# Adjacency counts by one-hot matmuls: two static edge tiles a window in a ring of eight, a one-tile loop, and tables written by ScalarE

**Profiler page.** How to read it: one execution, slowest core, us unless ns; L and a number is a source line. 1 busy time by engine, 2 the same in 40 slices (tenths; PEclk the granted TensorE clock), 3 DMA queues, 4 the chain that set the end, 5 groups by cost and what they waited for, 6 DMA issues and landing times. The chain is left out here.

```text
span 1594.5 us, 25000 instructions
## 1 busy us (share of the span) xinstructions
PE 1380.8 (87%) x7750; PEld 884.3 (55%) x7751; DVE 709.5 (44%) x1978; ACT 405.9 (25%) x684; POOL 206.3 (13%) x233
## 2 busy tenths in 40 slices
PE   1767556566899999999999999999997998699996
PEld 0233333333455575555556865555555887589896
DVE  7988667687510261101002430110102777477674
ACT  1123343344100250101002420110102333064452
POOL 3000000000000120000002400000003332324341
PEclk9987786777899999999999999999998999599998
DMA  0112343444302362201114631210216542134441
GB/s 14 28 45 57 74 84 72 74 77 83 87 16 74 98 196 83 81 0 41 47 63 122 176 112 41 82 41 0 84 50 205 156 125 99 56 121 157 142 150 40
DMA packets 131635, 133.63 MB, mean 84 GB/s; under 512 B 11782, under 2 KB 123490, under 8 KB 130347
## 3 DMA queue, kind: packets, MB, share of 16 engines
q1 hardware_dynamic: 127403, 123.65, 27.6%
q0 software_dynamic: 4096, 8.56, 1.7%
HBM read 69.05 MB, written 46.57 MB: 73 GB/s over the span
## 5 line engine op out<-in xcount | busy, mean ns | idle before, releaser
L1096 PE MATMUL banks<-AT,work 128*128 (+2 forms) x2254 | 430.5, 352 | 0.0
L494 PE MATMUL win_ps<-work 128*128 128x391 f16 x776 | 223.1, 416 | 147.5 <-DVE work L381 135.3
L1096 PEld LDWEIGHTS banks<-AT,work 128*128 (+1 forms) x2254 | 219.2, 97 | 210.1
L804 DVE TENSOR_SCALAR work<-banks,scale 128x446 f32<-128x446 f32 x30 | 20.5, 682 | 478.3 <-PE banks L1102 356.3
L381 DVE TENSOR_SCALAR work<-work 128x391 f16<-128x391 f16 x776 | 207.0, 321 | 0.1
L1113 PE MATMUL banks<-AT,work 128*128 128x446 f16 (+1 forms) x1050 | 199.0, 352 | 0.0
L494 PEld LDWEIGHTS win_ps<-work 128*128 128x128 f16 x776 | 74.0, 119 | 220.4 <-DVE work L381 163.6
L925 ACT ACTIVATE work<-banks,scale 128x447 f32<-128x447 f32 (+1 forms) x40 | 25.3, 632 | 523.5 <-PE banks L1102 371.7
L469 ACT ACTIVATE work<-win_ps 128x391 f16<-128x391 f32 x200 | 96.1, 498 | 234.2 <-PE win_ps L494 232.7
L1113 PEld LDWEIGHTS banks<-AT,work 128*128 128x128 f16 x1050 | 102.1, 97 | 96.4
L774 POOL TENSOR_TENSOR agg_lo<-work,agg_hi 128x512 fp32r<-128x512 f32 (+3 forms) x75 | 80.9, 1080 | 537.6 <-ACT agg_hi L942 530.3
(11 more groups left out here) (209 smaller groups left out, 1622.5 us busy)
## 6 DMA issues: line engine op xcount, KB each, us to landing
AT<-work SPq DMA_DIRECT2D x200, 97.8 KB, 3.3
AT<-in_L_ffn_w SPq DMA_DIRECT2D x16, 1024.0 KB, 5.9
h_dram<-work SPq DMA_DIRECT2D x48, 256.0 KB, 2.6
work<-agg_dram SPq DMA_DIRECT2D x24, 512.0 KB, 4.1
agg_dram<-work SPq DMA_DIRECT2D x40, 223.0 KB, 2.7
work<-h_dram SPq DMA_DIRECT2D x8, 1088.0 KB
agg_dram<-work SPq DMA_DIRECT2D x30, 223.5 KB, 2.9
rows_dram<-AT SPq DMA_DIRECT2D x24, 256.0 KB
```

Source lines behind the costliest of these rows:

```text
L494: return pe.matmul(win_ps[:, q % WBUF, 0:SC], dst_hot, src_hot[:, 0:SC], start=first, stop=last, skip_group_check=True)
L1096: pe.matmul(banks[:, c, 0:CS[c + 1] - CS[c]], parts[n % 2][:, part, bass.ds(d, 1), :].rearrange("p a f -> p (a f)"), AT[:, bass.ds(d, 1), ...
```

**Old kernel.**

- median of three runs: 1596.85 us
- the profiled execution: 1596.38 us, span 1594.5 us
- PE / PEld / DVE / ACT / POOL busy: 1380.8 / 884.3 / 709.5 / 405.9 / 206.3 us
- busy from 0 to 35 us: PE, DVE, ACT, POOL: 1.99, 24.66, 4.43, 14.33 us
- busy from 200 to 300 us: PE, DVE, ACT, POOL: 61.04, 70.53, 41.77, 4.49 us
- granted TensorE clock, 200 to 300 us and 420 to 1594 us: 0.74 and 0.98

**Reference program.**

```python
dst = jnp.minimum((3125 * uniform(key, (50000,)) ** 2.0).astype(jnp.int32), 99999)
_o = jnp.argsort(dst, stable=True)
src, dst = src[_o], dst[_o]
...
row = jnp.concatenate([edge_index[0], loop])      # src and a self loop
col = jnp.concatenate([edge_index[1], loop])      # dst and a self loop
deg = segment_sum(ones_like(row), row)
norm = rsqrt(deg)[row] * rsqrt(deg)[col]
h = relu(segment_sum((x @ W)[col] * norm[:, None], row) + b)    # three times
```

**Change tried.** Windows have two static edge tiles instead of three and near keys are kept in copies of two instead of four, so the static narrow table has 256 columns instead of 512. The ring of static tables holds eight windows instead of four. VectorE's loop runs one destination tile a turn: near keys and fine parts of even and odd tiles lie behind each other, and the offset of the odd ones is added to the ranges (`side`). ScalarE writes the key table and copies the turned fields, which GpSimd and VectorE did, and GpSimd's constants come in another order.

```diff
-GT = 3
-KEYS = 4
+GT = 2
+KEYS = 2
-RING = 4
+RING = 8
...
-        near_keys = area(2 * XT * KEYS // 2).bitcast(F16).rearrange("p (b t g) -> p b t g", b=2, g=KEYS)
-        iota_row = area(200).bitcast(F16)
-        low_of, key_of = area(ET), area(ET)
+        near_keys = area(2 * XT * KEYS // 2).bitcast(F16).rearrange("p (t g) -> p t g", g=KEYS)
+        iota_row = area(WPT * P // 2).bitcast(F16)
+        low_of, key_of = area(2 * XT), area(ET)
...
-            pool.iota(iota_keys, [[1, WPT * P], [0, KEYS]], base=0, channel_multiplier=0,
+            pool.iota(side, [[0, (NT + 1) // 2], [XT, 2], [0, WPT]], base=0, channel_multiplier=0,
                       allow_small_or_imprecise_dtypes=True).then_inc(consts_set, 1)
...
-            dve.wait_ge(consts_set, 9)
+            dve.wait_ge(consts_set, 4)
...
-            dve.wait_ge(turned, 1)
-            dve.tensor_copy(low_of, prep_ps[:, 0, :]).then_inc(ranges_set, 1)
-            dve.wait_ge(turned, 2)
-            dve.tensor_copy(key_of, prep_ps[:, 1, :]).then_inc(ranges_set, 1)
...
-            dve.tensor_scalar(ranges[:, 0:NW, 1], lo_f, float(XT - KEYS), None, ALU.min).then_inc(ranges_set, 1)
+            dve.scalar_tensor_tensor(out=ranges[:, 0:NW, 1], in0=lo_f, scalar=float(XT - KEYS), in1=side[:, 0:NW],
+                                     op0=ALU.min, op1=ALU.add).then_inc(ranges_set, 1)
...
-            load_ranges(0, 0)
-            with dve.Fori(0, NT // 2) as pair:
-                for b in range(2):
-                    destinations(pair * 2 + b, b, False)
-            destinations(NT - 1, 0, True)
+            load_ranges(0)
+            with dve.Fori(0, NT) as d:
+                for q in range(WPT - 1):
+                    block(d, q, range_regs[2 * q], range_regs[2 * q + 1])
+                dve.reg_mov(last_n, range_regs[2 * WPT - 2])
+                dve.reg_mov(last_first, range_regs[2 * WPT - 1])
+                statistics(d)
+                load_ranges(d + 1)
+                block(d, WPT - 1, last_n, last_first)
...
+            act.wait_ge(consts_set, 5)
+            act.activation(iota_keys, iota_row.rearrange("p (c o) -> p c o", o=1).to_broadcast([P, WPT * P, KEYS]),
+                           ACT.Copy).then_inc(row_set, 1)
+            act.wait_ge(turned, 2)
+            act.activation(key_of, prep_ps[:, 1, :], ACT.Copy).then_inc(fields_set, 1)
             act.wait_ge(consts_set, 10)
-            act.wait_ge(ranges_set, 2)
+            act.wait_ge(fields_set, 1)
             bring_keys_near(0)
+            act.activation(low_of.rearrange("p (b t) -> p b t", b=2),
+                           prep_ps[:, 0:1, 0:XT].to_broadcast([P, 2, XT]), ACT.Copy).then_inc(fields_set, 1)
             bring_keys_near(1)
```

More of the change, by code:

```diff
@@ L236, in adjacency @@
         key_base = sb("key_base", [P, NT], F32)
+        side = area((NT + 1) * WPT)
         one16 = sb("one16", [P, 2], F16)
@@ L254, in adjacency @@
         keys_near, hots_ready = sem("keys_near"), sem("hots_ready")
+        row_set, fields_set = sem("row_set"), sem("fields_set")
         more_ready = [sem(f"more_ready_{g}") for g in range(MORE)]
@@ L291, in _ @@
             pool.memset(ident[:, :], 0.0).then_inc(pool_step, 1)
[L292 to L296, removed]
             pool.iota(win_lo, [[P, NW]], base=0, channel_multiplier=0,
@@ L305, in _ @@
                       allow_small_or_imprecise_dtypes=True).then_inc(consts_set, 1)
-            pool.iota(iota_row, [[1, 400]], base=0, channel_multiplier=0,
+            pool.iota(iota_row, [[1, WPT * P]], base=0, channel_multiplier=0,
                       allow_small_or_imprecise_dtypes=True).then_inc(consts_set, 1)
+            pool.wait_ge(pool_step, 1)
+            pool.affine_select(out=ident[:, :], in_=ident[:, :], compare_op=ALU.not_equal, fill=1.0, base=0,
+                               pattern=[[-1, P]], channel_multiplier=1).then_inc(pool_step, 1)
+            pool.wait_ge(pool_step, 2)
+            pool.tensor_copy(ident16[:, :], ident[:, :]).then_inc(consts_set, 1)
             pool.memset(ranges[:, NW:NW + WPT, :], 1).then_inc(consts_set, 1)
@@ L316, in _ @@
             pool.partition_all_reduce(reach_all, reach_1, P, RMAX).then_inc(reach_set, 1)
-            pool.wait_ge(ranges_set, 4)
+            pool.wait_ge(ranges_set, 2)
+            pool.wait_ge(fields_set, 2)
             pool.memset(AT[:, :, SQ * SC:NP], 0.0).then_inc(consts_set, 1)
@@ L370, in _ @@
                               ALU.logical_shift_right).then_inc(ranges_set, 1)
-            dve.tensor_scalar(ranges[:, 0:NW, 1], lo_f, float(XT - KEYS), None, ALU.min).then_inc(ranges_set, 1)
-            dve.wait_ge(ranges_set, 4)
             dve.wait_ge(consts_set, 11)
+            dve.scalar_tensor_tensor(out=ranges[:, 0:NW, 1], in0=lo_f, scalar=float(XT - KEYS), in1=side[:, 0:NW],
+                                     op0=ALU.min, op1=ALU.add).then_inc(ranges_set, 1)
+            dve.wait_ge(ranges_set, 2)
+            dve.wait_ge(fields_set, 2)
+            dve.wait_ge(row_set, 1)
             more = dve.alloc_register("dve_more")
             tile = dve.alloc_register("dve_edge_tile")
-            range_regs = [[dve.alloc_register(f"dve_range_{b}_{n}") for n in range(2 * WPT)] for b in range(2)]
+            range_regs = [dve.alloc_register(f"dve_range_{n}") for n in range(2 * WPT)]
+            last_n, last_first = dve.alloc_register("dve_last_n"), dve.alloc_register("dve_last_first")
             dve.reg_mov(more, 0)
@@ L381, in wide, with narrow, load_ranges @@
                 return dve.tensor_scalar(hots[:, 0:SC], iota_row[:, 0:SC], low_of[:, bass.ds(t, 1)], None, ALU.is_equal)
-            def narrow(hots, b, q, t, count):
+            def narrow(hots, q, t, count):
                 return dve.tensor_tensor(hots, iota_keys[:, q * P:(q + 1) * P, 0:count],
-                                         near_keys[:, b, bass.ds(t, 1), 0:count].to_broadcast([P, P, count]),
+                                         near_keys[:, bass.ds(t, 1), 0:count].to_broadcast([P, P, count]),
                                          ALU.is_equal)
-            def load_ranges(d, b):
-                dve.load(range_regs[b], ranges[0:1, bass.ds(d * WPT, WPT), :].rearrange("p w r -> p (w r)"))
+            def load_ranges(d):
+                dve.load(range_regs, ranges[0:1, bass.ds(d * WPT, WPT), :].rearrange("p w r -> p (w r)"))
             def statistics(d):
@@ L394, in statistics, with block @@
                 dve.bn_stats(stats[:, bass.ds(d, 1), :].rearrange("p a s -> p (a s)"), x_tile).then_inc(stats_set, 1)
-            def block(d, b, q):
-                n = dve.snap(range_regs[b][2 * q], min_val=1, max_val=XT // MORE + 1)
-                first = dve.snap(range_regs[b][2 * q + 1], min_val=0, max_val=XT - KEYS)
+            def block(d, q, n_reg, first_reg):
+                n = dve.snap(n_reg, min_val=1, max_val=XT // MORE + 1)
+                first = dve.snap(first_reg, min_val=0, max_val=2 * XT - KEYS)
                 if q == 0:
@@ L401, in block @@
                 dve.wait_ge(win_ready, d * WPT + (q + 1))
-                narrow(dst_hots[:, q % RING, :, :], b, q, first, KEYS)
+                narrow(dst_hots[:, q % RING, :, :], q, first, KEYS)
                 for g in range(GT):
@@ L406, in block @@
                 with dve.If(n > 1):
-                    dve.reg_add(tile, range_regs[b][2 * q + 1], GT)
+                    dve.reg_add(tile, first_reg, GT)
                     with dve.Fori(1, n):
                         c = dve.snap(more, min_val=0, max_val=NW * (XT // MORE + 1))
-                        at = dve.snap(tile, min_val=GT, max_val=XT - MORE)
+                        at = dve.snap(tile, min_val=GT, max_val=2 * XT - MORE)
                         for half in range(2):
                             dve.wait_ge(more_free[half], c + 1)
-                            narrow(dst_more[:, half, :, :], b, q, at + 2 * half, MORE // 2)
+                            narrow(dst_more[:, half, :, :], q, at + 2 * half, MORE // 2)
                             for g in (2 * half, 2 * half + 1):
@@ L451, in bring_keys_near @@
             def bring_keys_near(d):
-                act.activation(near_keys[:, d % 2, :, :],
+                act.activation(near_keys[:, d % 2 * XT:(d % 2 + 1) * XT, :],
                                bass.AP(key_of.tensor, key_of.offset, [key_of.ap[0], [1, XT], [1, KEYS]]),
                                ACT.Identity, bias=key_base[:, d:d + 1]).then_inc(keys_near, 1)
+            act.wait_ge(consts_set, 5)
[3 more added lines that the diff above has]
+            act.activation(key_of, prep_ps[:, 1, :], ACT.Copy).then_inc(fields_set, 1)
             act.wait_ge(consts_set, 10)
-            act.wait_ge(ranges_set, 2)
+            act.wait_ge(fields_set, 1)
             bring_keys_near(0)
+            act.activation(low_of.rearrange("p (b t) -> p b t", b=2),
+                           prep_ps[:, 0:1, 0:XT].to_broadcast([P, 2, XT]), ACT.Copy).then_inc(fields_set, 1)
```

(3 more changed lines are left out.)

**Estimate beforehand.** The prediction took VectorE to set the pace in the adjacency stage, the first 400 us or so of 1594.5, with changes reaching the end one for one: -12 + 27 + 25 - 10 = +30, about 1627 us, range 1575 to 1665.

**After the run.** Run time went down by 1.2%.

The kernel after takes 1577.74 us (median of four runs, 1575.94 to 1580.12) against 1597.42 us before: ratio 0.9879, 95% interval 0.9862 to 0.9897. It is about 20 us faster; 30 us slower was forecast, and the time lies just above the lower end of the range, on the other side.

The account below looks back on a forecast made before the run.

Parts of the forecast that it names:

- The term for the loop: VectorE's jumps back in the adjacency stage: twice as many, +46 us at the same price each, 0 at half; +25 taken.
- The case that the prediction named as the strongest against it: One-tile body short enough that jumping back costs nothing: -12 + 27 - 50 = -35, about 1562 us; faster by over 0.2%: 0.25.
- The term for two static tiles: VectorE's window tables: 66 us less over 200 windows, 69 extra groups of four 93 us more; net +27 us.
- The start: Before the first window: ScalarE writes the key table and two copies leave VectorE, about 12 us less.
- The ring: Ring of eight in the adjacency stage: may give back 10 us of the waits for TensorE.

**Why the prediction was wrong.**

**The main cause of the gain is the length of VectorE's loop body.** The body of two destination tiles has 461 instructions and the new one of a single tile 215, counted in the built programs (counting every jump gives 9 to 17 more). The long one was fetched anew in every turn, the short one is not. Shown by runs: with the two-tile loop alone put back the kernel took 1629.4 us against 1577.7, and at three static tiles 1585.0 against 1533.3, both times 51.7 us; with the one-tile loop lengthened to some 458 instructions by 240 memsets that never execute it took 1756.5 us, and with 16 of them it took 1578.1. The lengthened loop has a long jump forward over the memsets besides its long jump back, and in its last turn the forward one alone cost 4.2 us; that the jump back costs by itself is shown by the two-tile loop, which has no jump over memsets. Both runs of the two-tile loop keep the new registers and the new order of loads, and have the old idle time for issue (63.7 and 51.3 us against 50.0 before), so the length is what is left. The traces show the mechanism: 78 instruction packets moved during the window loop before and 8 after, and VectorE's idle time for issue fell from 50.0 to 16.7 us. The Trainium skill ("Runtime: NRT & Kernel Launch", section on instruction fetch mechanics) says that the instruction memory of most engines holds two pages of 256 instructions, and that a taken branch to a target outside them waits for a DMA. The runs fit this and leave its limit open: bodies of 215, 231 and 234 instructions were not fetched anew, bodies of 429, 458 and 461 were, though all three are shorter than two pages of 256. Nothing between 234 and 429 was run, and whether the place where a body begins counts beside its length was not tried.

**The term for the loop had the wrong sign (the step that failed).** The prediction took VectorE's 49.8 us of idle time for issue as a price per jump, doubled the jumps, and put in +25 us, about halfway between full price (+46) and half price (0). But a jump has no fixed price: it costs 3.9 us more where the body of two tiles has to be fetched, 6.9 us more with the lengthened one-tile body and its two long jumps, and 0.54 us in all at the one looked at in the kernel after. Twice the jumps with half the body took away 51.7 us where +25 was put in, and more than the 47.0 us by which the idle time for issue fell: with the two-tile loop put back VectorE's idle time before the narrow tables was 102.8 us against 47.4, and of the 55.4 us between them 7.5 are waits for TensorE; TensorE waited 116.6 us for VectorE against 54.9. The case that the prediction named as the strongest against it, a body short enough that jumping back is free, is what happened; "faster" got a chance of one in four where the profile gave no reason to prefer the other. The count of instruction packets per turn, some six in the trace of before, was there to be read: a loop that fetches in every turn pays for fetching and not for the jump as such.

**The term for two static tiles was too small.** With two static tiles a window that touches three needs a whole group of four. The prediction took 0.33 us less a window and 69 groups more, and came to +27 us; the traces have about 0.37 us less a window (1.03 to 0.66) and 62 groups more (106 against 44), which by its own sum gives 62 x 1.35 - 200 x 0.37 = about +10 us of VectorE's work. Measured, with the ring at four in both, are 48.5 us (1581.8 against 1533.3). The sum was of VectorE's work alone, and most of the loss is waiting. Between these two kernels, from the first table to the end of the stage, VectorE's busy time grows by 16.2 us (286.6 to 302.9) and its idle time by 30.1 (30.0 to 60.1); 27.5 of the latter stand before narrow tables (27.9 to 55.4: waits for TensorE 22.6 to 38.9, issue 4.1 to 15.5). That the extra groups share one set of buffers, so that VectorE can't run ahead of TensorE through them, fits the waits but was not tried alone, and why issue grows stays open.

**The start was right.** Twelve us less were forecast, as VectorE's first range comparison would no longer last as long as GpSimd's writing of the key table, and two copies would leave VectorE. The comparison fell from 8.82 to 0.89 us and the first window's tables start 9.9 us earlier. With that part of the change alone (and the new registers, in the two-tile loop) they start 9.5 us earlier, and the kernel is 13.5 us faster (1585.0 against 1598.5); the few us beyond the start are not explained.

**The ring** was put at -10 us and is worth 3 to 4 us, hardly clear of noise: with a ring of four the kernel after takes 1581.8 us instead of 1577.7.

Put side by side, forecast and measured, the terms are: start -12 and -13.5, loop +25 and -51.7, two static tiles +27 and +48.5, ring -10 and -4.1, together +30 and -20.8. These runs lead step by step from the kernel before to the kernel after, so that they add up to about the measured -19.7 is no proof; that the loop gave 51.7 us at both settings of the static tiles is. That the time still fell within the stated range, 1575 to 1665 us, is luck: the loss of the static tiles was larger than forecast and hid most of the loop's gain. Half of the change undoes most of what the other half brings: with three static tiles and keys in fours kept, and a ring of four, the kernel takes 1533.3 us.

**What to carry to other kernels.**

Before a loop's body is unrolled or shortened, read the instruction queues in the window of the loop: if packets are fetched in every turn, try a shorter body, even if it jumps more often: here halving it took 47.0 of 63.7 us of idle time for issue away with twice the jumps. Where work is cut into a static part and groups of a fixed size, count how many cases fall just over the edge, and price them with the waits that the groups bring, not with the work of one engine. When a change has several parts, try them crossed: here a gain of 20 us hid one of 52 and a loss of 48.

**What the runs showed of the hardware that was not expected.**

- Instructions that are never executed cost 178.7 us here: 240 of them in a loop body of 24 jumps back, 6.9 us of issue a turn, where 16 cost nothing that shows.
- A turn of a body that doesn't fit fetched about six packets of 8 KB (5.7 at 429 instructions, 6.0 at 458), yet stood 3.9 us more in one and 6.9 in the other. The padded one jumps forward over the memsets and then back; in its last turn, without the jump back, VectorE stood 4.2 us, where with 16 memsets it stood 0.2.
- VectorE's idle time for issue is 16.7 us with two static tiles and 4.1 with three, in loops neither of which is fetched anew. The runs leave it open; the ring is not the reason (15.5 us with a ring of four), and the kernel after with 16 memsets, which is as fast, has 11.2 us.
